# An attention and feed-forward kernel on eight cores: matmuls on ones placed ahead of TensorE's first step

### What does this kernel compute?

```python
# layer 0, a cross-attention block on ctx
q, k, v = x @ Wq + bq, ctx @ Wk + bk, ctx @ Wv + bv
x = x + softmax(q k^T / 4) v @ Wo + bo
x = x + gelu(x @ W1 + b1) @ W2 + b2
# layer 1: causal self-attention with rotary positions
h = ln(x); q, k, v = rope(h @ sa_wq + sa_bq), rope(h @ sa_wk + sa_bk), h @ sa_wv + sa_bv
x = x + softmax(causal(q k^T / 4)) v @ sa_wo + sa_bo
# then cross-attention on ctx with rotary positions, then feed-forward
h = ln(x); x = x + cross(h, ctx) @ ca_wo + ca_bo
h = ln(x); x = x + gelu(h @ fc1_w + fc1_b) @ fc2_w + fc2_b
```

### Which lines change?

VectorE's first two instructions become the writing of 1.0 into two tiles: `ones`, 128x512 in fp32, in the space of `out_t`, and `ones_r`, 128x256 in fp32r, in the space of `max_row`. TensorE waits for them and runs, ahead of `ckeys`, four fp32 matmuls of 128x128 by 128x512 into bank 7, then rounds of matmuls whose stationary and moving tiles have 32 or 64 rows, each row tile of a round going into a bank of its own, and last four fp32r matmuls over all 128 rows. By the loops of the diff these are 12, 16, 12, 8, 24 and 16 matmuls in row tiles. What they write is read by nobody. All else stands as it was.

```diff
+        ones = out_t[0][:, 0:2, :].rearrange("p a n -> p (a n)")
+        ones_r = max_row[0][:, 0, :]
...
+            pe.wait_ge(own["ones"], 1)
+            for n in range(4):
+                mm(banks[7][:], ones[:, 0:P], ones, True, True)
+            pe.wait_ge(own["ones"], 2)
+
+            def in_rows(rows, cols, width, into, dt=None):
+                for a in range(0, P, rows):
+                    for b in range(0, P, cols):
+                        tile = ones_r if dt else ones
+                        mm(banks[into + a // rows][b:b + cols, 0:width], tile[a:a + rows, 0:cols], tile[a:a + rows, 0:width],
+                           True, True, (a, b))
+
+            for n in range(3):
+                in_rows(32, P, 512, 4 * (n % 2))
+            for n in range(4):
+                in_rows(32, P, 256, 4 * (n % 2))
+            for n in range(6):
+                in_rows(64, P, 256, 2 * (n % 4), F32R)
+            for n in range(4):
+                in_rows(64, P, 256, 2 * (n % 4))
+            for n in range(3):
+                in_rows(32, 64, 256, 4 * (n % 2))
+            for n in range(4):
+                in_rows(32, P, 64, 4 * (n % 2))
+            for n in range(4):
+                mm(banks[n][:, 0:256], ones_r[:, 0:P], ones_r, True, True)
...
             dve = Once(dve)
             n_own_hid = 0
+            nc.vector.memset(ones, 1.0).then_inc(own["ones"], 1)
+            nc.vector.memset(ones_r.bitcast(F32), 1.0).then_inc(own["ones"], 1)
```

More of the change, by code:

```diff
@@ L853, in build @@
         stored = sem("stored")
-        own = {n: sem(f"{n}_own") for n in ("clear_split", "hid")}
+        own = {n: sem(f"{n}_own") for n in ("clear_split", "hid", "ones")}
         def end_of(engine, step):
```

### What does the profiler show before the change?

How to read it: one execution, slowest core, us unless ns; L and a number is a source line. 1 busy time by engine, 2 the same in 40 slices (tenths; PEclk the granted TensorE clock), 3 DMA queues, 4 the chain that set the end, 5 groups by cost and what they waited for, 6 DMA issues and landing times.

```text
span 200.5 us, 3956 instructions; the slowest of 8 cores (195.3 to 200.5 us)
## 1 busy us (share of the span) xinstructions
PE 175.0 (87%) x1484; PEld 150.3 (75%) x1484; DVE 139.9 (70%) x302; ACT 112.7 (56%) x242; POOL 75.1 (37%) x98
## 2 busy tenths in 40 slices
PE   0379997896999999898999999999958958999992
PEld 0369975765999998797756767767837934999992
DVE  5256698885428899998999794735965784477441
ACT  4034178878344349829978528786426517824440
POOL 4112072503897124653349411546321201242400
PEclk9999999999999999999999999999966997999999
DMA  5899925654000001142012000000000000000101
GB/s 134 214 282 265 316 58 165 157 159 127 36 3 0 0 3 52 47 116 55 0 57 53 1 4 3 0 3 0 3 3 2 0 7 0 0 3 0 52 3 54
DMA packets 7923, 12.22 MB, mean 61 GB/s; under 512 B 1536, under 2 KB 3168, under 8 KB 7904
## 3 DMA queue, kind: packets, MB, share of 16 engines
q1 hardware_dynamic: 7904, 11.97, 21.0%
HBM read 11.34 MB, written 0.52 MB: 59 GB/s over the span
## 4 chain that ended last, share of the span: by engine, by line
PE 56%; DVE 12%; DMA 11%; issue 6%; ACT 6%; POOL 3%; SPq 3%; POOLq 0%
PE bank L1001 45%; PE bank L1110 4%; DMA ident<-in_ident 4%; DMA stage<-in_w 4%; SPq L770 3%; PE bank L1068 3%; DMA stage<-in_wo 3%; PE bank L1218 2%; DMA stage<-in_wq 2%; ACT probs L1335 2%; DVE neg_max L1559 1%; DVE kstack L1548 1%; PE bank L1156 1%; DVE raw L1480 1%; POOL split L1707 1%
## 5 line engine op out<-in xcount | busy, mean ns | idle before, releaser
L1335 ACT ACTIVATE probs<-bank 128x512 f32<-128x512 f32 x56 | 29.9, 605 | 13.8 <-PE bank L1001 13.7
L1565 DVE TENSOR_REDUCE neg_max<-bank 128x1 f32<-128x512 f32 (+3 forms) x44 | 25.3, 634 | 2.0 <-PE bank L1001 1.8
L1359 ACT ACTIVATE gelu<-bank,cols 128x256 f32<-128x256 f32 x32 | 14.9, 478 | 20.0 <-PE bank L1001 20.0
L1742 POOL TENSOR_SCALAR_AFFINE_SELECT probs<-probs 128x256 f32<-128x256 f32 (+1 forms) x24 | 12.6, 531 | 21.4 <-ACT probs L1335 21.0
L1001 PE MATMUL bank<-turned_hi,up_w_hi 128*128 128x256 f32 x64 | 18.8, 294 | 0.0
L1001 PE MATMUL bank<-down_w_hi,hid_hi 128*128 128x256 f32 x64 | 18.5, 289 | 0.1
L1001 PE MATMUL bank<-turned_hi,up_w_lo 128*128 128x256 f32 x64 | 18.2, 284 | 0.0
L1001 PE MATMUL bank<-turned_lo,up_w_hi 128*128 128x256 f32 x64 | 18.2, 284 | 0.0
L1001 PE MATMUL bank<-down_w_hi,hid_lo 128*128 128x256 f32 x64 | 18.0, 282 | 0.0
L1735 POOL TENSOR_TENSOR hid_lo<-gelu,hid_hi 128x256 fp32r<-128x256 f32 x15 | 11.5, 773 | 17.2 <-DVE hid_hi L1594 17.0
L1001 PE MATMUL bank<-down_w_lo,hid_hi 128*128 128x256 f32 x64 | 17.9, 280 | 0.0
(11 more groups left out here) (154 smaller groups left out, 502.4 us busy)
## 6 DMA issues: line engine op xcount, KB each, us to landing
stage<-in_w SPq DMA_DIRECT2D x16, 256.0 KB, 3.0
rows_bc<-in_rows SPq DMA_DIRECT2D x1, 896.0 KB, 9.7
norm_rows<-in_norm SPq DMA_DIRECT2D x3, 256.0 KB, 5.2
stage<-in_x SPq DMA_DIRECT2D x2, 256.0 KB, 4.5
stage<-in_wq SPq DMA_DIRECT2D x2, 256.0 KB, 3.2
ctx_ck<-in_ck SPq DMA_DIRECT2D x2, 256.0 KB, 5.6
ctx_rows<-in_ctx_rows SPq DMA_DIRECT2D x2, 256.0 KB, 8.1
ctx_cv<-in_cv SPq DMA_DIRECT2D x2, 256.0 KB, 8.0
```

Source lines behind the costliest of these rows:

```text
L1335: last = nc.scalar.activation(probs[u][:], src[:], ACT.Exp, scale=SCALE)
L1359: last = nc.scalar.activation(into[:], src[:, 0:TH], ACT.Gelu_apprx_tanh, bias=col("b11" if l else "b10", c))
L1565: last = nc.vector.tensor_reduce(neg_max[h][:, i, j:j + n], src[:, 0:n * width].rearrange("p (a k) -> p a k", a=n), AX.X, ALU.max, negate= ...
L1742: last = nc.gpsimd.affine_select(out=t, in_=t, compare_op=ALU.is_ge, fill=0.0, base=0, pattern=[[0, len(entries)], [1, P]], channel_multip ...
```

### How long did it take before?

| | before |
|---|---|
| time, median of 2 runs | 200.28 us (199.95 to 200.62) |
| the profiled execution's own time | 202.19 us |
| its span, slowest core (core 3) | 200.5 us |
| spans of the eight cores | 195.3 to 200.5 us |
| TensorE matmuls busy | 175.0 us (87%), 1484 instructions |
| VectorE / ScalarE / GpSimd busy | 139.9 / 112.7 / 75.1 us |
| chain that ended last, by engine | PE 56%, DVE 12%, DMA 11%, issue 6%, ACT 6% |

### Did it help?

The edit cost 1.2% of the run time.

| | before | after |
|---|---|---|
| time, median | 200.43 us (10 runs, 199.2 to 202.46) | 202.75 us (11 runs, 201.96 to 203.37) |
| ratio to before | | 1.012, 95% interval 1.0086 to 1.0154 |
| the profiled execution's own time | 202.19 us | 202.42 us |
| spans of the eight cores | 195.3 to 200.5 us | 198.3 to 200.7 us |
| TensorE matmuls | 175.0 us, 1484 records | 183.8 us, 1660 records |

What follows compares the result with a forecast made beforehand. The early chain of waits through TensorE was taken to rule: the block delays the opening's end by about 1.2 us, imperfect overlap makes it 1.7 us in all, giving 202.0 us, range 197.5 to 206.5 us.

Steps and rivals of the forecast that it cites:

- Slow until about 24 us, and fast work would halve it: TensorE's opening, 8.24 to 24.36 us: 14.9 us of half-pace work, about 7.5 us at full pace, some 9 us with ScalarE and VectorE turns.
- the sum: Whole kernel: opening done about 1.2 us later, imperfect overlap added, 1.7 us of loss in all, giving 202.0 us.
- The length of the block: Inserted TensorE matmuls: ones at about 1.6 us, first four 5.8 us, rounds and last four 8.7 us, real start near 16.2 us.
- Full overlap inside a round: Row-tile rounds of the block: small tiles run at once, so rounds cost 2.6 + 1.7 + 0.6 + 1.7 + 1.3 + 0.4 us.
- From the first real step to the fp32 matmuls on `ctx_cv`: TensorE's opening behind the block: at full pace from near 16.2 us to near 25.5 us, against 8.24 to 24.36 us before.
- TensorE has few gaps behind it, so the loss is kept: TensorE after the opening: the delay of about 1.2 us carries to the end; imperfect overlap makes it 1.7 us.
- The strongest way to the other side: Opening: pace rises at once, denser rounds, real work by 12 us, slow stretch done 3.5 us sooner, 196.8 us; over 2% faster 0.12.

### Why was the prediction right, and which term was too small?

**The main cause.** The inserted matmuls on ones (the block) stand in TensorE's fixed order ahead of the first real step, the keys of the context, and last until 17.9 us, while that step could start at 8.2 us, when `ctx` is in, and the transposes behind it at 14.1 us, when `ident` is in. The faster pace that they bring takes the opening, from the first real step to the first transpose of the maxima, from 17.0 us to 10.2 us, but the start has moved by 9.7 us. The balance on the slowest core is a loss of 2.9 us at that transpose (25.2 to 28.1 us), and 2.3 us are lost in the median time. Runs that changed nothing but the block show it, beside a kernel before of 199.76 us in their session: with only the first four matmuls of the block the kernel took 198.54 us, with the block cut to end at about 12 us 196.65 us, and with the rounds doubled, which moved the first real step by another 10.3 us, 214.14 us. Call that transpose (`ident,neg_max`) the mark. The kernel before was traced twice. In the profiled executions the time less the latest core's mark is constant within 1.4 us, but for the first trace of before:

| kernel | first real step, us | mark, latest core, us | own time of that execution, us | rest, us |
|---|---|---|---|---|
| four whole matmuls only | 7.4 to 8.1 | 23.8 | 198.49 | 174.7 |
| block ends near 12 us | 11.1 to 12.6 | 22.9 | 196.61 | 173.8 |
| before, second trace | 7.2 to 8.0 | 25.2 | 198.91 | 173.7 |
| before, first trace | 6.9 to 8.4 | 25.2 | 202.19 | 177.0 |
| after | 17.5 to 18.4 | 28.6 | 202.42 | 173.8 |
| ten matmuls on a corner | 18.7 | 31.0 | 205.83 | 174.8 |
| rounds twice | 27.3 to 28.8 | 39.0 | 214.04 | 175.1 |

The two traces of before have the same mark and differ by 3.3 us behind it, more than the 2.3 us between the medians of before and after: a single execution can't weigh this change, the medians and the row of block lengths do. The core with the latest mark isn't always the slowest one either: with the rounds twice it had the shortest span of the eight, 209.5 us. The table shows how the time moves with the start, and not one core's chain.

**"Slow until about 24 us, and fast work would halve it": right for the core that I read.** The first trace's page is that of the slowest core, where the pace rose at 24.1 us. On the other seven it rose at 10.4 to 16.9 us, and on several it fell again soon after. That doesn't spoil the sum, since the metric follows the slowest core, and a second trace of the unchanged kernel has such a core too (rise at 24.0 us). But it hid where the largest gain lay: the change makes the cores alike (their mark comes within 1.0 us of each other, before within 4.7 us), and with a block cut to end at about 12 us the latest core's mark comes 2.3 us sooner than before and the typical core's at the same 22 us; that kernel was 1% faster than before. The Trainium skill, in "TensorE: Matmul & The Clock Gate", section "What's actually happening", says that "the default state is throttled, and activity releases the throttle"; the traces agree, with the first step at 2.07 us on an idle engine and 1.02 us behind the block. But not all activity did it here: behind ten matmuls on a corner of 32 rows and 32 columns, back to back for 17.2 us, the same step took 2.08 us.

**The length of the block: right in kind, 1.7 us too short.** I had the first real step at 16.2 us; it came at 17.93 us on the slowest core. The four whole matmuls and the 28 that follow were to end at 11.7 us and ended at 12.2 us. The rounds of 64 rows in fp32r were put at 0.6 us and took 0.8 us. The next 48 matmuls (64 rows by 256 columns, the half-width tiles, and the 64 columns) were put at 3.4 us and took 4.35 us, and the last four 0.6 us instead of 0.4 us. The largest part of what was missed, 0.62 us, is in the 16 matmuls of 64 columns, which took 1.05 us instead of the 0.43 us by their columns. Full overlap inside a round was right: the Trainium skill says in "TensorEngine Tiling (Array Packing)", section "Key Properties", that different tiles can load weights and multiply in parallel, and the trace agrees, with 28 matmuls in row tiles that would take 17 us one after the other (12 at 0.86 and 16 at 0.43 us) done in about 4.5 us.

**From the first real step to the fp32 matmuls on `ctx_cv`: right.** 9.3 us were predicted (16.2 to 25.5 us) and 9.30 us measured (17.93 to 27.23 us).

**"TensorE has few gaps behind it, so the loss is kept": right for the latest core, not for the typical one.** Against the second trace of before the latest core of the kernel after is 3.4 us behind at the mark and 3.5 us at the end, and the doubled rounds gave nothing back. The median core is 6.1 us behind at the mark and only 4.0 us at the end. A part of that shows in ScalarE's waits for pieces of the feed-forward weights (`down_w_hi`), 2.9 to 3.8 us in that trace and 1.5 to 1.9 us in the kernel after; its cause stays open. The metric follows the slowest core, so the sum was not hurt by it. The sum was 1.7 us of loss and 202.0 us in all; measured were 2.3 us and 202.75 us. With the block's true length the sum would have been a loss of some 3 us, a little over the measured one. That 202.0 us and 202.75 us lie so close is in part luck: executions of the kernel before spread from 199.2 to 202.46 us, and its two traces, 202.19 and 198.91 us, lie on either side of the median.

**The strongest way to the other side**, a pace that rises at once and a real start by 12 us, was priced at 196.8 us. The block cut so that it ended near 12 us gave 196.65 us. The condition wasn't met by the change as made, and the price came out for partly other reasons: 3.5 us of gain in the opening were priced, and 2.3 us are what the latest core's mark moved; beside a kernel before of 199.76 us that kernel is 1% faster, 2.0 us. The rest of the agreement is the lower level of that session.

### What carries over to other kernels?

Size the work that is put in front of a fixed order by the input that rules, and not by the pace of the engine alone: here the best of the blocks tried ended at about 12 us, the first real steps then filled TensorE for another 2.8 us, and by then `ident` was in. Beyond that length each us of block cost about one us of time. With too short a block nothing clear of noise was gained (198.54 us, ratio 0.9963), as the engine idled for 2.3 to 4.3 us before that input and fell back to half pace. Where eight cores share one time, look at the stretch on every core before pricing it: the page shows the slowest one, and its late rise in pace (24.1 us, against 10.4 to 16.9 us on the other seven) was the very thing to be won.

### What did the runs show of the hardware?

- Ten fp32 matmuls on 32 rows and 32 columns, back to back for 17.2 us, left TensorE at half pace (1.72 us each); with four on the whole array, followed by row tiles that together covered it, the pace rose at 5.7 to 7.7 us on all cores of the kernel after. Whole-array work alone does not fix the moment: in the first trace of before the rise came at 10.4 to 24.1 us by core, with work from 6.9 to 8.4 us on.
- With only the four whole matmuls ahead of the first step, an engine that had risen and then idled for 2.8 us was at 0.50 of the clock when it went on, and stayed there for another 10 us of nearly full work (core 4, clock back at 22.7 us).
- Sixteen fp32 matmuls of 64 columns in tiles of 32 rows took 1.05 us, 66 ns each; four overlapping tiles of 64 columns would be done in 0.11 us by the columns (a quarter of the 0.43 us of 256 columns), and a round took 0.26 us (a quarter of 1.05 us).
- Granted-clock records in the first stretch of a span read 1.00 even while matmuls ran at half pace; only their spacing shows the truth until the first event.
